# Two-layer transformer block: the first batch's last output product, norm, router and experts moved ahead of the second batch's

**Trace summary.** One profiled execution on the slowest core, in us unless ns is written; L12 is line 12 of the kernel. 1 busy time (PEld: TensorE's weight loads), 2 busy tenths in 40 slices (PEclk: granted clock), 3 DMA queues, 4 the chain that ended last, 5 costly groups with the idle time before them and its releaser, 6 DMA issues.

```text
span 938.1 us, 13860 instructions
## 1 busy us (share of the span) xinstructions
PE 817.8 (87%) x4634; PEld 479.8 (51%) x4634; DVE 599.1 (64%) x1556; ACT 516.6 (55%) x888; POOL 382.0 (41%) x430
## 2 busy tenths in 40 slices
PE   5889999999998897876949898878999999999858
PEld 2454343444354333666849775435555555554436
DVE  5867677677586857652215656777778778786151
ACT  3336574665665754333515573456777677676631
POOL 3407566676664755242060444462563132212100
PEclk9879999999999998987989995799999999999979
DMA  9300000000000000211111002000000000000001
GB/s 331 135 0 2 1 1 1 0 1 1 2 0 1 1 2 28 77 54 57 65 49 46 32 23 63 12 18 1 1 1 2 0 2 1 1 1 1 1 0 45
DMA packets 14541, 24.83 MB, mean 26 GB/s; under 512 B 3175, under 2 KB 9193, under 8 KB 14346
## 3 DMA queue, kind: packets, MB, share of 16 engines
q1 hardware_dynamic: 11800, 18.33, 5.6%
q0 software_dynamic: 2048, 4.20, 1.4%
q10 hardware_dynamic: 626, 1.43, 0.4%
HBM read 14.51 MB, written 9.44 MB: 26 GB/s over the span
## 4 chain that ended last, share of the span: by engine, by line
PE 63%; DVE 19%; ACT 6%; issue 5%; POOL 2%; another core or an unknown queue 2%; DMA 1%; ACTq 0%; SPq 0%; DVEq 0%; POOLq 0%
PE ps L1645 7%; PE ps L1683 6%; PE ps L1288 6%; PE ps L1280 6%; PE ps L1255 5%; PE ps L1665 4%; DVE ps L2465 4%; DVE mx_part L2468 3%; PE ps L1578 3%; PE ps L1296 3%; PE ps L1244 2%; ACT rounded L787 2%; DVE mx_part L1991 2%; PE ps L1570 2%
## 5 line engine op out<-in xcount | busy, mean ns | idle before, releaser
L1991 DVE TENSOR_REDUCE mx_part<-ps 128x1 f32<-128x512 f32 x256 | 163.1, 681 | 71.5 <-PE ps L1255 70.7
L1059 ACT ACTIVATE pt<-ps 128x1024 f32<-128x1024 f32 (+1 forms) x160 | 149.4, 939 | 85.8 <-PE ps L1665 82.0
L844 ACT ACTIVATE pt<-ps 128x512 f32<-128x512 f32 x256 | 140.8, 596 | 84.3 <-PE ps L1280 76.3
L1645 PE MATMUL ps<-rounded 128*128 128x128 f32 (+2 forms) x352 | 127.9, 396 | 15.3 <-DVE mx_part L2465 6.1
L2465 DVE CUSTOM_DVE_ANT_0 ps<-ps,wm 128x128 f32<-128x128 f32 (+3 forms) x256 | 120.0, 516 | 29.5 <-PE ps L1645 28.1
L1280 PE MATMUL ps<-rounded 100*128 100x512 f32 x256 | 121.2, 486 | 13.8 <-ACT pt L844 12.8
L787 ACT ACTIVATE rounded<-ps 128x512 fp32r<-128x512 f32 (+3 forms) x160 | 94.3, 591 | 50.1 <-PE ps L1244 20.6
L686 POOL TENSOR_SCALAR_AFFINE_SELECT pt<-pt 128x512 f32<-128x512 f32 x64 | 40.0, 639 | 199.2 <-ACT pt L1059 199.2
L1665 PE MATMUL ps<-rounded 128*128 128x512 f32 (+2 forms) x352 | 117.0, 373 | 0.7 <-ACT rounded L787 0.7
L1255 PE MATMUL ps<-rounded 98*128 98x512 f32 x256 | 105.8, 435 | 10.2 <-DVE rounded L1984 7.7
L2468 DVE TENSOR_REDUCE mx_part<-ps 128x1 f32<-128x512 f32 x128 | 82.7, 687 | 31.3 <-PE ps L1645 30.8
(11 more groups left out here) (302 smaller groups left out, 1316.9 us busy)
## 6 DMA issues: line engine op xcount, KB each, us to landing
wm<-in_wm SPq DMA_DIRECT2D x1, 4896.0 KB, 15.9
to_experts<-kstage SPq DMA_DIRECT2D x6, 512.0 KB, 4.7
of_experts<-pt SPq DMA_DIRECT2D x12, 256.0 KB, 2.0
kstage<-to_experts SPq DMA_DIRECT2D x10, 256.0 KB, 2.6
wm<-in_experts SPq DMA_DIRECT2D x1, 1028.0 KB
x<-in_x SPq DMA_DIRECT2D x4, 256.0 KB, 5.9
out<-x SPq DMA_DIRECT2D x4, 256.0 KB, 2.3
early<-in_wo ACTq DMA_DIRECT2D x1, 512.0 KB
```

The lines of the kernel that those rows point to most:

```text
L844: nc.scalar.activation(pt0(k, i), ps[:, ST0_BANKS[i % 2], :], ACT.Exp, scale=SCALE0).then_inc(exp_done, 1)
L1059: nc.scalar.activation(pt[:, 4 * (t % 2) + 2 * g:4 * (t % 2) + 2 * g + 2, 0:w], ps[:, ST1_BANKS[2 * g]:ST1_BANKS[2 * g] + 2, 0:w], ACT.Exp ...
L1645: ins = mm(bank[:, o:o + w], queries1(u, i), keys[:, 0:w], start=(o == 0), stop=(o == parts[-1][1]))
L1991: v.tensor_reduce(mx_part[u % 2][:, o:o + 1], ps[:, max_bank(u, n), :], AX_X, ALU.max).then_inc(max_done, 1)
```

**Old kernel.**

- median of 3 runs: 940.2 us (940.0 to 940.23)
- profiled execution: 939.98 us, span 938.1 us, granted clock 0.929
- TensorE busy: 817.8 us, 87%
- VectorE busy: 599.1 us, 64%
- ScalarE busy: 516.6 us, 55%
- GpSimd busy: 382.0 us, 41%
- chain that ended last: TensorE 63%, VectorE 19%, ScalarE 6%, issue 5%

**Task.**

```python
x = L0_attn_h_t                                  # [2, 1024, 128]
x = x + L0_attn(layernorm(x))                    # latent attention, 8 heads
x = x + L0_ffn(layernorm(x))                     # 8 experts, 2 of them per token, and a shared one
x = x + L1_attn(layernorm(x))                    # causal, 16 heads of 8, rope, then @ w_out
x = x + L1_ffn(layernorm(x))

def L1_ffn(x, Wr, br, W1, b1, W2, b2):
    scores0 = x[:, 0, :] @ Wr + br               # the first token of a batch chooses
    _, idx = jax.lax.top_k(scores0, 2)           # two experts for all 1024 tokens of it
    h = gelu(einsum('bsd,bkde->bkse', x, W1[idx]) + b1[idx][:, :, None, :])
    o = einsum('bkse,bkef->bksf', h, W2[idx]) + b2[idx][:, :, None, :]
    return sum(o, axis=1) / 2
```

**Modification.** Batch 0's output products, sums, norm and router are placed at steps 2 to 8 of the last unit. Its experts run between the pieces of batch 1's chain. The root of the last norm is three Newton steps on VectorE, per chunk, in place of ScalarE's square root. The bias b2 is laid out over 128 partitions behind the other expert weights (385 columns in place of 257), and GpSimd adds it to x; the TensorE product that added it is gone.

```diff
-LAST_NORM_ORDER = (0, 2, 1, 3)
+OUT_TURN, OUT_MM = {(2, 0): 0, (2, 1): 1}, {(3, 1): 0, (4, 0): 1}
+LAST_TURN, ROUTE_AT, CHOOSE_AT = {(6, 1): 0, (7, 1): 1}, (7, 0), (8, 1)
+OUT_ADD_AT, ROUTE_DVE_AT = {3: 0, 4: 1}, 7
...
 # GpSimd, after its last mask
+            for b in range(B):
+                pool.wait_ge(chosen_ok, TOPK * (b + 1))
...
+                for c in range(b * QH, (b + 1) * QH):
+                    pool.wait_ge(last_xn, (c + 1) * TC)
+                    xc = x[:, c * TC:(c + 1) * TC, :]
+                    nc.gpsimd.tensor_tensor(xc, xc, half_b2[:, b].unsqueeze(1).broadcast_to([P, TC, D]),
+                                            ALU.add).then_inc(b2_add, 1)
...
 # ScalarE, in unit1 behind exps1(u, k, g, False), and after the last unit
+                        if u == U1 - 1:
+                            if (k, g) in OUT_TURN:
+                                out_turned(OUT_TURN[k, g])
+                            if (k, g) in LAST_TURN:
+                                last_turned(LAST_TURN[k, g])
+                            if (k, g) == CHOOSE_AT:
+                                choose(0)
...
+            def choose(b):
+                if b == 0:
+                    act.wait_ge(exp1_in, 16)
+                act.wait_ge(idx_ok, b + 1)
+                for k in range(TOPK):
+                    e = act.value_load(idx_i[0:1, b, k:k + 1], min_val=0, max_val=E1 - 1)
+                    copy(chosen[:, b, k, :], experts1[:, bass.ds(e, 1), :].rearrange("p o n -> p (o n)")).then_inc(chosen_ok, 1)
...
+            nc.scalar.activation(gelu_first[:], zero[0:1, :], ACT.Gelu)
             context1_T(U1 - 1, 1)
...
+            for k in range(2):
+                gelu(0, k)
+            out_turned(2)
+            out_turned(3)
+            for k in range(2):
+                gelu(1, k)
+            last_turned(2)
+            choose(1)
+            last_turned(3)
+            for c in (2, 3):
                 for k in range(2):
+                    gelu(c, k)
...
 # TensorE: called in unit 7 at (k, 0), between the scores of a step, and at (k, 1), behind its values
+            def last_at(k, end):
+                if (k, end) in OUT_TURN:
+                    out_turns(OUT_TURN[k, end])
+                if (k, end) in OUT_MM:
+                    out_mms(OUT_MM[k, end])
+                if (k, end) == ROUTE_AT:
+                    route(0)
+                if (k, end) in LAST_TURN:
+                    last_turns(LAST_TURN[k, end])
...
             values1(U1 - 1, (U1 - 1) % 2, K1 - 1)
+            hidden(0, 0)
             turn_context1(U1 - 1, 1, (ctx1_out, 4 * U1 - 2))
...
+            hidden(0, 1)
+            out_turns(2)
+            out_turns(3)
+            out_mms(2)
+            out_mms(3)
+            for k in range(2):
+                hidden(1, k)
+            expert_out(0)
+            last_turns(2)
+            expert_out(1, range(0, 2))
+            route(1)
+            expert_out(1, range(2, TC))
+            last_turns(3)
+            for k in range(2):
+                hidden(2, k)
+            for k in range(2):
+                hidden(3, k)
+                if k == 0:
+                    expert_out(2)
+            expert_out(3)
...
 # VectorE: in unit1, after step k, and after the last unit
                     if k == K1 - 2:
                         contexts_out1(u, 0)
+                    if u == U1 - 1 and k in OUT_ADD_AT:
+                        add_output2(OUT_ADD_AT[k])
+                        last_norm(OUT_ADD_AT[k])
+                    if u == U1 - 1 and k == ROUTE_DVE_AT:
+                        route1(0)
...
+            def add_output2(c):
+                dve.wait_ge(o1_mm, c + 1)
+                xc = x[:, c * TC:(c + 1) * TC, :].rearrange("p t n -> p (t n)")
+                v.tensor_tensor(xc, ps[:, OUT1_BANKS[c], :], xc, ALU.add).then_inc(o1_add, 1)
...
+                    n = ls.mark(v.bn_stats(stats[:, t, :], x[:, t, :]))
...
+                    ls.mark(v.bn_aggr(mv[:, t, :], stats[:, t, :]))
...
             contexts_out1(U1 - 1, 1)
...
+            add_output2(2)
+            last_norm(2)
+            add_output2(3)
+            route1(1)
+            add_expert(0)
+            last_norm(3)
+            add_expert(1)
+            for c in (2, 3):
+                add_expert(c)
```

More of the change, by code:

```diff
@@ L187 @@
 RANKS_AT, COUNTS_AT, SLOTS_AT, EXPERTS_AT, SHARES_AT = (0, 1), 2, 3, 4, (5, 6)
-LAST_NORM_ORDER = (0, 2, 1, 3)
 NEWTON = 3
+W_EXP1 = 3 * D + 1
+OUT_TURN, OUT_MM = {(2, 0): 0, (2, 1): 1}, {(3, 1): 0, (4, 0): 1}
+LAST_TURN, ROUTE_AT, CHOOSE_AT = {(6, 1): 0, (7, 1): 1}, (7, 0), (8, 1)
+OUT_ADD_AT, ROUTE_DVE_AT = {3: 0, 4: 1}, 7
 N_NORM = 2 * TC + 5 + 3 * NEWTON
@@ L338, in build @@
         idx_i = sb("idx_i", [1, B, 2], I32)
[L340 to L344, removed]
+        experts1 = wm[:, 0:E1, WCOLS - W_EXP1:WCOLS]
+        chosen = wm[:, 4:4 + B * TOPK, 0:W_EXP1].rearrange("p (b k) n -> p b k n", b=B)
+        half_b2 = wm[:, E0, 0:B * D].rearrange("p (b n) -> p b n", b=B)
         x_in = [sem(f"x_in{i}") for i in range(NCH)]
@@ L386, in build @@
         o1_turn, o1_T, o1_mm, o1_add = map(sem, ("o1_turn", "o1_T", "o1_mm", "o1_add"))
-        rt_mm, rt_step, idx_ok, chosen_ok, b2_ok = map(sem, ("rt_mm", "rt_step", "idx_ok", "chosen_ok", "b2_ok"))
+        last_step, last_xn, last_turn, last_xT = map(sem, ("last_step", "last_xn", "last_turn", "last_xT"))
+        rt_mm, rt_step, idx_ok, chosen_ok, b2_step, b2_add = map(
+            sem, ("rt_mm", "rt_step", "idx_ok", "chosen_ok", "b2_step", "b2_add"))
         f_mm, gelu_done, y_mm, y_add = map(sem, ("f_mm", "gelu_done", "y_mm", "y_add"))
@@ L418, in build @@
         FRONT_BANKS = (6, 6, TURN1_BANK, TURN1_BANK)
+        OUT1_TURN_BANKS, OUT1_BANKS, LAST_BANKS = (0, 1, 4, 5), (0, 1, 6, 7), (0, 1, 4, 5)
+        ROUTE1_BANKS, HIDDEN_BANKS, Y_BANKS = (0, 6), (0, 1), (2, 3)
         def max1_bank(u, s):
@@ L441, in up_bank, with out_T, gelu_pt @@
             return 6 if n == 1 else 2 + gate_bank(n)
+        def out_T(c):
+            return xnT[:, S + c * CH:S + (c + 1) * CH] if c < QH else pt[:, 4 + c % 2, :]
+        def gelu_pt(c, k):
+            return pt[:, (0, 2, 6, 0)[c] + k, :]
         N_FIXED, N_ROWS_FIRST, N_ROWS = 1, 4, 5
@@ L505, in _ @@
             sp.dma_start(experts1, d["experts1"]).then_inc(exp1_in, 16)
-            sp.dma_start(b2_all, d["b2"]).then_inc(exp1_in, 16)
             od = out.rearrange("(c t p) m -> c p t m", p=P, t=TC)
@@ L779, in _ @@
                     mask(u, k)
+            for b in range(B):
+                pool.wait_ge(chosen_ok, TOPK * (b + 1))
+                b2 = [chosen[:, b, k, 2 * D + 1:W_EXP1] for k in range(TOPK)]
+                nc.gpsimd.tensor_tensor(half_b2[:, b], b2[0], b2[1], ALU.add).then_inc(b2_step, 1)
+                pool.wait_ge(b2_step, 2 * b + 1)
+                nc.gpsimd.tensor_scalar(half_b2[:, b], half_b2[:, b], 0.5, None, ALU.mult).then_inc(b2_step, 1)
+                pool.wait_ge(b2_step, 2 * b + 2)
+                for c in range(b * QH, (b + 1) * QH):
[3 more added lines that the diff above has]
+                                            ALU.add).then_inc(b2_add, 1)
         @block.scalar
@@ L801, in half_ln_act @@
                                      ACT.Sqrt).then_inc(ln_root, 1)
[L803 to L810, removed]
             def first_xnT(c):
@@ L1067, in context1_T, with out_turned, last_turned, gelu @@
                 copy(cT[:, n, :], ps[:, CTX_BANK, :]).then_inc(ctx1_T, 1)
+            def out_turned(c):
+                act.wait_ge(o1_turn, c + 1)
+                copy(out_T(c), ps[:, OUT1_TURN_BANKS[c], :]).then_inc(o1_T, 1)
+            def last_turned(c):
+                act.wait_ge(last_turn, c + 1)
+                copy(xnT[:, c * CH:(c + 1) * CH], ps[:, LAST_BANKS[c], :]).then_inc(last_xT, 1)
+            def choose(b):
[5 more added lines that the diff above has]
+                    copy(chosen[:, b, k, :], experts1[:, bass.ds(e, 1), :].rearrange("p o n -> p (o n)")).then_inc(chosen_ok, 1)
+            def gelu(c, k):
+                if k == 0:
+                    act.wait_ge(chosen_ok, TOPK * (c // QH + 1))
+                act.wait_ge(f_mm, 2 * c + k + 1)
+                if c == NCH - 1 and k == 0:
+                    act.wait_ge(y_mm, 1)
+                nc.scalar.activation(gelu_pt(c, k), ps[:, HIDDEN_BANKS[k], :], ACT.Gelu,
+                                     bias=chosen[:, c // QH, k, 2 * D:2 * D + 1]).then_inc(gelu_done, 1)
             def first_unit1():
@@ L1143, in _ @@
                 unit1(u, u % 2, s=(u + 1 < U1), t=(u + 2 < U1))
+            nc.scalar.activation(gelu_first[:], zero[0:1, :], ACT.Gelu)
             context1_T(U1 - 1, 1)
[L1146 to L1167, removed]
-                for k in range(2):
[L1169 to L1173, removed]
+            for k in range(2):
[8 more added lines that the diff above has]
+            for c in (2, 3):
+                for k in range(2):
```

(186 more changed lines are left out.)

**After the run.** The edit saved 1.5% of the run time.

The changed kernel takes 925.88 us (median of 8, 922.51 to 928.68) against 940.1 us before (8 runs, 938.43 to 943.35): the ratio is 0.9847, 95% interval 0.9828 to 0.9866, 14.2 us less.

What follows compares the result with a forecast made beforehand. The prediction saw a serial 52.8 us chain at the end, and TensorE limiting the unit. Cutting the tail to 36.5 us gains 16, the unit costs 6, net 11 to 12: 928.5 us, 923 to 934 with 8 chances in 10.

Steps and rivals of the forecast that it cites:

- a shorter serial tail: After the last unit: 36.5 us in place of 52.8, 16 us gained, by moving two of four chunks out.
- a longer last attention unit: In the last unit: TensorE work, a wait at the second turn and weight copies make it 6 us longer in all.
- 3.5, 2 and 1 us for the unit: In the last unit: TensorE's turns and router 3.5 us, second turn's hold 2 us, copy of experts' weights perhaps 1 us.
- First output sum: Start of the tail: 5 us from the unit's end to the first output sum.
- one chunk's sum, statistics and norm: In the tail, after the first output sum starts: 6 us for one chunk's sum, statistics and norm.
- last norm: In the tail on VectorE, behind the router and first expert sum: 4 us for the last norm.
- the last two chunks' experts: Late in the tail: 10 us for two chunks of experts, ahead of the last sum and store.
- The 1.5 us set down for the turn: In the tail, after the last norm: 1.5 us to turn the normalized chunk before the experts.
- might run slow after a thin stretch: Expert products in the tail: may stay slow, 771 ns each at 908.33 against 495 ns at 924.39.
- the second turn's wait for its norm: In the unit, at the seventh step: VectorE needs some 12 us for both norms, holding TensorE 2 us more.
- The copies of the expert weights: In the last unit: copying the experts' weights adds perhaps 1 us.
- the way to a slower kernel: Router's late choice and copies stall ScalarE's exponentials; unit grows 18 us instead of 6, kernel 942 us; slower has chance 0.03.

**Why the prediction was right, and what its sum left out.**

**The result lies where it was forecast.** 928.5 us, 923 to 934, faster with 0.94; it took 925.88 us. The forecast set a shorter serial tail against a longer last attention unit, and both terms have the right sign and nearly the right size. They were not added up rightly: 3.5, 2 and 1 us for the unit are 6.5 and not 6, and 16 less 6 is a gain of 10 us, not the 11 to 12 behind the 928.5. By its own terms the forecast is about 930 us, inside the same range, and the gain of 14.2 us is well above it.

**The tail: 36.5 us forecast, 33.67 measured, from 52.78.** First output sum 4.75 us after the last context's evacuation (5 forecast); one chunk's sum, statistics and norm to the next chunk's sum 5.5 us (6); that chunk's sum and statistics 2.0 us (2.5); router 1.9 us and first expert sum 0.6 us (3 and 1); last norm 4.65 us (4); the last two chunks' experts 9.85 us (10), the last sum and store 3.44 us (3.5). The 1.5 us set down for the turn were too much: the third chunk's hidden products, which do not need the turned fourth, follow it after 0.9 us. That these products might run slow after a thin stretch was rightly feared: they took 0.68 us each, at a granted clock of 0.63, after TensorE had waited 6.17 us.

**The unit: 6 us forecast, 4.85 measured.** Moved TensorE work 3.70 us (3.5 forecast), the second turn's wait for its norm 1.18 us (2 forecast). The copies of the expert weights, 0.96 us on ScalarE, added little or nothing to that (1 forecast). With the first batch's work put behind the unit, the unit took 23.33 us, as before the change, to the hundredth. So the way to a slower kernel, an 18 us longer unit by stalled exponentials, was never near.

**What failed is the account of where the gain comes from.** The forecast put the whole 16 us of the tail down to half of the chunks leaving it, and the bias product that leaves TensorE had no term of its own. The 10 us for two chunks of experts hold only without it: with the bias kept on TensorE that stretch took 15.6 us instead of 9.85, 1.6 of them by a lower clock. Nor does the time test this account, since the range also holds the 931.4 us that either part of the change took alone.

The two parts were run apart. With the bias alone moved to GpSimd, in the old order, the kernel took 931.42 us, 9.2 us less than the 940.6 us before. With the first batch moved and the bias kept on TensorE it took 931.39 us, again 9.2 us less (ratios 0.9901 and 0.9907, each known to 0.3 or 0.4%, some 3 us). With both it takes 14.2 us less. **The main cause is therefore double, two parts of about equal size: the second batch no longer waits behind the first in the tail, and 16 one-row products left TensorE, where in the old order all of them stood on the path that ends last.** The traces, from the start of the last unit to the end, give 10.6 us for the bias alone and 7.8 us for the move alone. One stretch in each pair of traces ran at different granted clocks, for 1.3 and 1.6 us; without these the two are 9.3 us each.

They do not add up to 18.4, because with the first batch moved the bias is worth less. In the second batch's two chunks, its eight products cost 4.1 us at the full clock. The first batch's eight stand in the gaps of the second batch's chain and held up its router by 1.9 us. Against that, GpSimd's additions made the last norm 1.1 us longer. That is 4.9 us, where all 16 products gave back 9.1 us in the old order; the difference, 4.2 us, is as much as is missing, which the medians give only to a few us.

**Why the bias product is worth that much.** It was thought to cost the 0.41 us between its start and the next block's. Taken away, it gave back 0.58 us per block of 128 tokens: blocks with it followed each other after 1.05 us; without it 32 MATMUL, eight blocks, took 3.73 us, 0.47 per block, at the same granted clock of 1.00. The Trainium skill, "TensorE: Matmul & The Clock Gate", section "Why this matters for your kernels", says that a single matmul over 32 rows takes as long as one over 128. No run here has one over 32 rows. A product over one row, placed between full ones, cost more than that here, 0.58 us against 0.23 for one of the two full products of a block; the measurement decides. Why the products beside it become longer was not tested.

**The gaps of the second batch's chain were nearly free.** With the first batch's experts put behind that chain, two chunks of 3.69 us came to the end and the kernel took 933.54 us, 7.7 us more than the changed kernel. Taking them out did not shorten the chain: its last chunk was turned 20.0 us after the last context's evacuation instead of 19.5. But TensorE's granted clock was lower in that execution, which made the chain some 0.9 us longer (its output products took 2.11 us to the first sum instead of 1.20). So at the full clock the experts cost the chain about 0.4 us, an estimate from these times.

**Where the place inside the unit counts.** With the first batch's sums, norms and router just behind the unit, its experts following them, and everything else as in the change, it took 935.42 us, 9.5 us more, and 4.0 us more than the old order with the bias moved, a difference that the two intervals only just separate (0.9934 to 0.9973 against 0.9866 to 0.9937). The new order and the norm by chunks with three correction steps each are thus, together, no gain when nothing of them lies in the unit: VectorE was busy 29.80 us in that tail against 17.83 us in the old order with the bias moved. They pay because half of them lies in the unit, where VectorE had been idle for 20.96 of 23.33 us. How much of the 4.0 us is the steps, how much the order, and how much GpSimd's additions beside them was not run apart.

**What the change leaves.** In the tail TensorE still waits 6.17 us for the last chunk's normalized tiles, while the third chunk's hidden products stand behind that turn in its order, though their inputs are there from 904.91 on (third chunk turned at 900.55, weights copied at 904.91, turn of the fourth at 908.31). Whether another order gains here was not tried.

**What to carry to other kernels.**

In a serial tail, price each small operation by what the time between its neighbours becomes without it, not by its own row: a one-row product that adds a bias cost 0.58 us where the trace suggested 0.41, and there were sixteen of them. When a kernel ends in the same chain for two independent halves, put one half's chain where its main engine idles (here VectorE, 2.37 us busy in 23.33); the stage that took it in grew here only by what the move brought to the engine that bounds it, 3.70 us, and by the wait for a result that was not ready at its place, 1.18 us. Parts of a change that shorten the same work do not add: run each alone before crediting one of them with the whole. And before two traces are compared to the microsecond, look at the granted clock of the same stretch in both: here it made 1.3 to 1.6 us in single stretches.

**What was not expected of the hardware.**

**VectorE is held up beside GpSimd's additions.** Four tiles of 128x128 normalized in 1.11 us alone took 1.97 us where GpSimd's addition of 128x512 ran beside them; operations on 128x4 values that take 0.16 us took 1.15 and 1.19 us beside two such additions, with the first batch's norms behind the unit. In the changed kernel:

```profile
904.99 0.45 POOL L799 TENSOR_TENSOR wm<-wm 128x128 f32<-128x128 f32 x1 [13.25 <-ACT wm L815]
905.05 0.41 DVE L2571 TENSOR_TENSOR lnv<-lnv 128x4 f32<-128x4 f32 x1
...
906.14 1.26 POOL L806 TENSOR_TENSOR x<-x,wm 128x512 f32<-128x512 f32 x1
```

The tiny operation that starts at 905.05 ends at 905.46, as GpSimd's from 904.99 does at 905.44. The Trainium skill, "SBUF — State Buffer", section "Who interferes with whom", says that VectorE and GpSimd share a pair of ports which one instruction holds to its end, and that an operation with two inputs there contends for it, as does a fast form of tensor_scalar. The rows of the small operations agree; which form of tensor_scalar the tiles took, no row shows. With no additions on GpSimd the same tiles took 1.11 us and the same small operation 0.16. Here it cost 1.1 us of the last norm (0.86 and 0.25), on the path that ends last, and is part of the price of the bias on GpSimd.

**TensorE's clock fell in one execution of a thin stretch and not in others.** From the last context's evacuation to the first output sum, TensorE's granted clock was 1.00 with the first batch's experts in that stretch, and 0.73 without them, a mean between its two levels of 2.4 and 1.2 GHz. It is tempting to say that the work in the gaps kept the clock up. But in the kernel before, which has no experts there either, it was 1.00. Columns as above: the changed kernel, the one with the experts last, and the kernel before:

```profile
888.83:893.60 4.77, 4.41 (x26) 3.00 (x27) 0.57 (x3) 2.95 (x6) 2.83 (x3) 1.00 0.00 0
```
```profile
890.87:896.30 5.43, 4.10 (x22) 3.63 (x23) 0.55 (x2) 1.79 (x4) 2.81 (x3) 0.73 0.00 0
```
```profile
885.32:889.84 4.52, 2.94 (x22) 2.47 (x23) 0.55 (x2) 1.68 (x3) 0.00 (x0) 1.00 0.01 4
```

In the second and in the third, TensorE waited about equally long ahead of the turns, 0.72 us for the evacuated context and 0.67 or 0.68 for VectorE. So what brought the clock down in the second stays open, and each row is one execution.
